# Experts' second product taken half by half, with a semaphore, a scaling and a scatter for each half of y

### Which function is being tuned?

```python
x = x + xattn(_layernorm(x), ctx_1024, ctx_1024, wq, bq, wk, bk, wv, bv)   # x: 16 x 128 x 256
x = x + ffn(_layernorm(x), Wg, bg, W1, b1, W2, b2)

# ffn: 8 experts, top 2, hidden size 1024
gate = softmax(x @ Wg + bg)
topk_scores, topk_idx = top_k(gate, 2)
topk_scores = topk_scores / (sum(topk_scores) + 1e-08)
combine_w = einsum("bsk,bske->bse", topk_scores, one_hot(topk_idx, 8))
for e in range(8):
    h = gelu(x @ W1[e] + b1[e])
    y = h @ W2[e] + b2[e]
    output = output + y * combine_w[..., e:e+1]
```

### What does the change do?

The second product runs over all chunks of the second half, and then over all chunks of the first half. A semaphore `y1_ps` tells that the second half is complete (it is raised by the first matmul of the first half), `y_ps` that the first half is. VectorE scales each half after its own semaphore; in the item that also prepares the next expert's weights, the third of four quarters now lies between the two scalings. Each half has its own scatter semaphore. The scatter of the second half is issued before the one of the first half, and each item copies its row numbers once instead of through three tiles.

```diff
-            def second_product(par, halves, hp):
+            def second_product(par, half, hp):
+                y = ps[:, PT + half, 0:D]
                 for f in range(FC):
                     if f % 2 == 0:
                         pe.wait_ge(h_sb, hp + f // 2 + 3)
-                    for half in halves:
-                        y = ps[:, PT + half, 0:D]
-                        h_hi_f, h_lo_f = (h[:, f, half * P:(half + 1) * P] for h in (hT_hi, hT_lo))
-                        pe.matmul(y, h_lo_f, w2_hi[par][:, f, :], start=(f == 0), stop=False)
-                        pe.matmul(y, h_hi_f, w2_lo[par][:, f, :], start=False, stop=False)
-                        m = pe.matmul(y, h_hi_f, w2_hi[par][:, f, :], start=False, stop=(f == FC - 1))
+                    h_hi_f, h_lo_f = (h[:, f, half * P:(half + 1) * P] for h in (hT_hi, hT_lo))
+                    m = pe.matmul(y, h_lo_f, w2_hi[par][:, f, :], start=(f == 0), stop=False)
+                    if f == 0 and half == 0:
+                        m.then_inc(y1_ps, 1)
+                    pe.matmul(y, h_hi_f, w2_lo[par][:, f, :], start=False, stop=False)
+                    m = pe.matmul(y, h_hi_f, w2_hi[par][:, f, :], start=False, stop=(f == FC - 1))
                 return m
...
                 if may_be_half:
                     with pe.If_ne(second_half, 0):
-                        second_product(par, [1], hp)
-                    second_product(par, [0], hp).then_inc(y_ps, 1)
+                        second_product(par, 1, hp)
                 else:
-                    second_product(par, [0, 1], hp).then_inc(y_ps, 1)
+                    second_product(par, 1, hp)
+                second_product(par, 0, hp).then_inc(y_ps, 1)
...
+            def scale_half(half, k, weight):
+                dve.wait_ge((y_ps, y1_ps)[half], k)
+                dve.wait_ge(put_s[half], k * 16)
+                dve.scalar_tensor_tensor(yw[half][:], ps[:, PT + half, 0:D], weight, b2w[:, half, :],
+                                         ALU.mult, ALU.add).then_inc((y_s, y1_s)[half], 1)
...
                 if next_par is not None:
-                    for j in range(3):
+                    for j in range(2):
                         low_quarter(e, next_par, j)
-                dve.wait_ge(y_ps, k)
                 dve.wait_ge(b2w_s, k)
-                dve.wait_ge(put_s, k * 32)
-                for half in range(2):
-                    m = dve.scalar_tensor_tensor(yw[half][:], ps[:, PT + half, 0:D],
-                                                 cw_now[:, half, bass.ds(e, 1)], b2w[:, half, :],
-                                                 ALU.mult, ALU.add)
-                m.then_inc(y_s, 1)
+                scale_half(1, k, cw_now[:, 1, bass.ds(e, 1)])
+                if next_par is not None:
+                    low_quarter(e, next_par, 2)
+                scale_half(0, k, cw_now[:, 0, bass.ds(e, 1)])
                 if next_par is not None:
                     low_quarter(e, next_par, 3)
...
-            def add_rows():
-                for half in range(2):
-                    pool.indirect_dma_start(out_rows, bass.IndirectOffsetOnAxis(put_idx[:, half:half + 1], 0),
-                                            yw[half][:], None, bounds_check=N - 1, oob_is_err=False,
-                                            compute_op=ALU.add).then_inc(put_s, 16)
+            def add_rows(half):
+                pool.indirect_dma_start(out_rows, bass.IndirectOffsetOnAxis(put_idx[:, half:half + 1], 0),
+                                        yw[half][:], None, bounds_check=N - 1, oob_is_err=False,
+                                        compute_op=ALU.add).then_inc(put_s[half], 16)
...
-            def put_rows(k, col):
-
-                wait_alone(pool, put_s, (k - 2) * 32)
-                wait_alone(pool, put_q, k * 3)
-                pool.tensor_copy(put_idx[:], put_next[:]).then_inc(put_q, 1)
-                wait_alone(pool, put_q, k * 3 + 1)
-                pool.tensor_copy(put_next[:], put_new[:]).then_inc(put_q, 1)
-                wait_alone(pool, put_q, k * 3 + 2)
-                pool.tensor_copy(put_new[:], ids_put[:, bass.ds(col, 2)]).then_inc(put_q, 1)
+            def put_rows(k):
+
+                for half in range(2):
+                    wait_alone(pool, put_s[half], (k - 2) * 16)
+                pool.tensor_copy(put_idx[:], ids_put[:, bass.ds(pool.snap(col_of_put), 2)]).then_inc(put_q, 1)
+                wait_alone(pool, put_q, k - 2)
+                wait_alone(pool, y1_s, k)
+                add_rows(1)
                 wait_alone(pool, y_s, k)
-                add_rows()
+                add_rows(0)
+                pool.reg_mov(col_of_put, col_of_next)
```

More of the change, by code:

```diff
@@ L177, in build_xattn_moe @@
         get_idx = sb("get_idx", [P, 2], I32)
-        put_new = sb("put_new", [P, 2], I32)
-        put_next = sb("put_next", [P, 2], I32)
         put_idx = sb("put_idx", [P, 2], I32)
@@ L295, in build_xattn_moe @@
         h_sb = sem("hidden_pairs_split")
+        y1_ps = sem("second_half_of_y_in_psum")
         y_ps = sem("y_in_psum")
         b2w_s = sem("weighted_bias_done")
+        y1_s = sem("second_half_of_y_scaled")
         y_s = sem("y_scaled")
         cw_moved = sem("cw_moved")
-        put_s = sem("rows_added")
-        put_q = sem("put_queue_moved")
+        put_s = [sem("first_half_rows_added"), sem("second_half_rows_added")]
+        put_q = sem("put_indices_copied")
         block = stack.enter_context(nc.Block())
@@ L400, in _ @@
             total = sp.snap(done)
-            wait_alone(sp, put_s, (total + 1) * 32)
+            for half in range(2):
+                wait_alone(sp, put_s[half], (total + 1) * 16)
         @block.tensor
@@ L677, in first_item @@
                     pe.wait_ge(first_h_act, f + 1)
-                    for half in range(2):
+                    for half, signal in ((1, y1_ps), (0, y_ps)):
                         m = pe.matmul(ps[:, PT + half, 0:D], h_raw[:, f, half * P:(half + 1) * P], w2_raw[0][:, f, :],
                                       start=(f == 0), stop=(f == FC - 1))
-                m.then_inc(y_ps, 1)
+                        if f == FC - 1:
+                            m.then_inc(signal, 1)
             def item(phase, par, may_be_half=True):
@@ L1226, in _ @@
             dve.memset(cw_next[:], 0.0).then_inc(xt_sb, 2)
-            dve.memset(cw_now[:], 0.0).then_inc(y_s, 2)
+            did(dve.memset(cw_now[:], 0.0))
+            dve.memset(yw[1][:], 0.0).then_inc(y1_s, 2)
+            dve.memset(yw[0][:], 0.0).then_inc(y_s, 2)
             dve.memset(h_chunk[:, 0, 0:1], 0.0).then_inc(h_sb, 2)
@@ L1329, in _ @@
             dve.scalar_tensor_tensor(ids_put[:], ids[:], -1.0, ids_f[:], ALU.add, ALU.add).then_inc(lists, 1)
-            dve.wait_ge(y_ps, 1)
-            dve.wait_ge(b2w_s, 1)
-            dve.wait_ge(put_s, 32)
-            for half in range(2):
-                m = dve.scalar_tensor_tensor(yw[half][:], ps[:, PT + half, 0:D], cw_early[:, half, 0:1], b2w[:, half, :],
-                                             ALU.mult, ALU.add)
-            m.then_inc(y_s, 1)
+            def scale_half(half, k, weight):
[3 more added lines that the diff above has]
+                                         ALU.mult, ALU.add).then_inc((y_s, y1_s)[half], 1)
+            dve.wait_ge(b2w_s, 1)
+            for half in (1, 0):
+                scale_half(half, 1, cw_early[:, half, 0:1])
             g = dve.alloc_register("dve_item")
@@ L1435, in _ @@
             settle()
-            pool.memset(yw[0][:], 0.0).then_inc(consts, 1)
+            pool.memset(put_idx[:], SKIP).then_inc(consts, 1)
             def ln1_rstd(part):
@@ L1475, in get_rows @@
                                             ).then_inc(gat, 16)
-            def add_rows():
-                for half in range(2):
-                    pool.indirect_dma_start(out_rows, bass.IndirectOffsetOnAxis(put_idx[:, half:half + 1], 0),
-                                            yw[half][:], None, bounds_check=N - 1, oob_is_err=False,
-                                            compute_op=ALU.add).then_inc(put_s, 16)
-            for rows_of in (put_idx, put_next, put_new):
-                pool.memset(rows_of[:], SKIP).then_inc(put_q, 1)
-            did(pool.memset(yw[1][:], 0.0))
+            def add_rows(half):
+                pool.indirect_dma_start(out_rows, bass.IndirectOffsetOnAxis(put_idx[:, half:half + 1], 0),
+                                        yw[half][:], None, bounds_check=N - 1, oob_is_err=False,
+                                        compute_op=ALU.add).then_inc(put_s[half], 16)
             ln1_rstd(0)
@@ L1491, in _ @@
             add_value_bias(0, 0)
-            pool.wait_ge(put_q, 3)
             settle()
             pool.wait_ge(consts, 1)
-            add_rows()
+            pool.wait_ge(y1_s, 2)
+            pool.wait_ge(y_s, 2)
+            add_rows(1)
+            add_rows(0)
             groups(pool, body)
```

(32 more changed lines are left out.)

### Where does the old version spend its time?

How to read it: one execution, slowest core, us unless ns; L and a number is a source line. 1 busy time by engine, 2 the same in 40 slices (tenths; PEclk the granted TensorE clock), 3 DMA queues, 4 the chain that set the end, 5 groups by cost and what they waited for, 6 DMA issues and landing times.

```text
span 427.2 us, 12701 instructions
## 1 busy us (share of the span) xinstructions
PE 391.6 (92%) x4348; PEld 364.7 (85%) x4349; DVE 295.9 (69%) x825; ACT 233.5 (55%) x497; POOL 182.5 (43%) x246
## 2 busy tenths in 40 slices
PE   3899999989999984999999999999999999999990
PEld 3788888878887863888999999999999999999990
DVE  5468787876787885567757946969595956855550
ACT  3387755646566542427546635767374745744440
POOL 5154111111111113117556755767656665764553
PEclk9999999989999998699999999999999999999996
DMA  7981111111111012038932742545445232131330
GB/s 215 378 286 41 38 39 52 47 44 40 47 37 29 26 29 75 27 101 242 343 58 39 219 67 38 167 109 201 83 129 145 40 54 38 31 50 28 50 50 4
DMA packets 33030, 39.90 MB, mean 93 GB/s; under 512 B 6684, under 2 KB 29160, under 8 KB 32872
## 3 DMA queue, kind: packets, MB, share of 16 engines
q1 hardware_dynamic: 23904, 29.04, 20.8%
q0 software_dynamic: 8448, 10.16, 13.5%
q10 hardware_dynamic: 648, 0.31, 0.3%
HBM read 31.03 MB, written 10.03 MB: 96 GB/s over the span
## 4 chain that ended last, share of the span: by engine, by line
PE 64%; DVE 12%; issue 11%; DMA 5%; POOL 3%; ACT 2%; POOLq 1%; ACTq 0%; DVEq 0%
PE ps L637 8%; PE ps L638 8%; PE ps L642 7%; PE ps L653 7%; PE ps L654 7%; PE ps L655 7%; DMA rows<-token_table,get_idx 4%; DVE negmax L958 4%; PE ps L622 2%; PE ps L669 2%; PE ps L452 2%; PE ps L476 2%; PE ps L485 2%; PE ps L458 2%; PE ps L491 2%
## 5 line engine op out<-in xcount | busy, mean ns | idle before, releaser
L868 ACT ACTIVATE h_chunk<-ps,bias_now 128x256 f32<-128x256 f32 x160 | 75.9, 476 | 100.3 <-PE ps L642 88.5
L1479 POOL DMA_INDIRECT out<-yw,put_idx x44 | 74.4, 1690 | 24.2 <-issue 14.4
L637 PE MATMUL ps<-xT_hi,w_hi 128*128 128x256 f32 x320 | 82.9, 281 | 1.7 <-issue 1.7
L638 PE MATMUL ps<-xT_hi,w_lo 128*128 128x256 f32 x320 | 82.3, 279 | 0.0
L653 PE MATMUL ps<-w_hi,hT_lo 128*128 128x256 f32 x280 | 79.9, 285 | 0.0
L654 PE MATMUL ps<-w_lo,hT_hi 128*128 128x256 f32 x280 | 78.2, 279 | 0.0
L655 PE MATMUL ps<-w_hi,hT_hi 128*128 128x256 f32 x280 | 78.2, 279 | 0.0
L642 PE MATMUL ps<-xT_lo,w_hi 128*128 128x256 f32 x320 | 63.4, 279 | 0.0
L637 PEld LDWEIGHTS ps<-xT_hi,w_hi 128*128 128x128 f32 x320 | 60.0, 188 | 2.5 <-issue 2.5
L638 PEld LDWEIGHTS ps<-xT_hi,w_lo 128*128 128x128 f32 x320 | 60.1, 188 | 0.0
L1357 DVE TENSOR_TENSOR hT_lo<-h_chunk,hT_hi 128x512 fp32r<-128x512 f32 x80 | 55.6, 695 | 2.8
(11 more groups left out here) (198 smaller groups left out, 693.0 us busy)
## 6 DMA issues: line engine op xcount, KB each, us to landing
w_raw<-in_L_ffn_W SPq DMA_DIRECT2D x18, 1024.0 KB, 6.5
ctxT<-in_ctx SPq DMA_DIRECT2D x16, 128.0 KB, 2.2
out<-x SPq DMA_DIRECT2D x16, 128.0 KB, 1.7
token_table<-xn SPq DMA_DIRECT2D x16, 128.0 KB, 1.7
x_all<-in_x SPq DMA_DIRECT2D x1, 1536.0 KB, 9.6
b_bc<-in_L_ffn_b SPq DMA_DIRECT2D x1, 1024.0 KB, 14.8
out<-yw,put_idx POOLq DMA_INDIRECT x44, 3.9
rows<-token_table,get_idx POOLq DMA_INDIRECT x40
```

Source lines behind the costliest of these rows:

```text
L637: pe.matmul(hidden, w_hi[:, c, :], xT_hi[:, c, :], start=(c == 0), stop=False)
L638: pe.matmul(hidden, w_lo[:, c, :], xT_hi[:, c, :], start=False, stop=False)
L868: act.activation(h_chunk[:, f % 4, :], ps[:, HB[f % 4], 0:ITEM], ACT.Gelu_apprx_tanh, bias=bias_now[par][:, f:f + 1]).then_inc(h_act, 1)
L1479: pool.indirect_dma_start(out_rows, bass.IndirectOffsetOnAxis(put_idx[:, half:half + 1], 0), yw[half][:], None, bounds_check=N - 1, oob_is ...
```

### How long did it take before?

| what | value |
|---|---|
| median of 3 runs | 428.52 us (425.75 to 429.62) |
| profiled execution, own time | 428.91 us |
| profiled execution, span | 427.2 us |
| granted TensorE clock, mean | 0.975 of full speed |
| PE busy | 391.6 us (92%) |
| DVE busy | 295.9 us (69%) |
| ACT busy | 233.5 us (55%) |
| POOL busy | 182.5 us (43%) |
| chain that ended last | PE 64%; DVE 12%; issue 11%; DMA 5%; POOL 3%; ACT 2% |

### Faster or slower?

About level: a run takes 0.37% more time than it did.

The changed kernel takes 430.54 us (median of 20 runs, 427.51 to 431.38), the kernel before 428.97 us in the runs beside them. The ratio is 1.0037, with a 95% interval from 1.0019 to 1.0055: slower by 0.8 to 2.4 us. The profiled execution spans 428.0 us (427.2 before).

What follows compares the result with a forecast made beforehand. TensorE was taken to bound the expert stage. Gathers 0.5, one scatter 1.9 and one scaling 0.4 us summed to 2.8 us saved at most, 2.5 likely: 426.0 us forecast, range 423.4 to 428.6 us.

Steps and rivals of the forecast that it cites:

- the change removes no matmul: Expert stage, where TensorE sets the pace: the same matmuls remain, so no time was counted for them.
- Giving VectorE and GpSimd less and earlier work: Expert stage: second half earlier for VectorE and two index copies fewer per item for GpSimd, taken as 0.
- The opening's gathers: Opening of the expert stage, where gathers land late: at most 0.5 us saved, since they wait mainly for transposed rows.
- The tail: After the last matmul: only one scatter left behind it, 1.9 us saved, and one scaling off the path, about 0.4 us.
- The way to slower that the forecast named: Second product: fourth hidden pair needed sooner, VectorE's split 0.5 us late in 15 items, 7.5 us; slower by over 1%: 0.05.

### Why was the prediction wrong?

**The main cause of the slowdown is where the tiles lie in SBUF, and it is shown.** The change removes two small index tiles, which moves the transposed rows and the hidden layer 64 bytes down, and TensorE then takes 0.1 us more for each of the 20 first products (5.75 instead of 5.65 us in most) and 5.78 instead of 5.74 us for a second product with two halves. With the 64 bytes put back and all else of the change kept, both durations return, and the kernel takes 426.57 us beside 428.64 us of the kernel before (ratio 0.9972, 0.9936 to 1.0008). With the tiles moved by the same 64 bytes in the kernel before and no instruction changed, it is slower by a ratio of 1.0047 (1.0020 to 1.0075), as slow as the changed one (1.0037).

**The step that failed was "the change removes no matmul", taken to mean that TensorE's stage keeps its length.** The forecast put the change of that stage at 0, and it was about +3 us. The bound was read rightly: from 300 to 340 us PE is busy 40.00 of 40.00 us before and after. But the number of matmuls was held constant and their duration with it. The stage grew from 226.2 to 229.4 us: 2.3 us in the first products, 0.9 us in the second products with two halves. About 0.4 us of it looks like chance: two products of the profiled execution before ran fast, and which ones do differs between executions. Because the stage has next to no slack, 0.1 us in an item goes to the end undiminished. That the diff dropped two tile declarations was visible, and was priced at nothing.

**Giving VectorE and GpSimd less and earlier work was rightly put at 0 there.** GpSimd's load from 300 to 340 us fell from 23.67 to 21.22 us, and VectorE's waiting for second products before it scales from 37.2 to 18.7 us for the first halves (with 8.8 us for the second halves beside it); PE was busy all through in both kernels, so nothing came of it. The opening's gathers, put at 0.5 us at most, brought nothing either: from 190 to 245 us PE idled 2.4 us, and 2.3 us before.

**The tail was right in its sign and too large: 2.3 us forecast, 0.8 measured (10.3 to 9.6 us from the last matmul to the end).** Two things were missed.

- The sum let the second half's scatter leave while the last matmuls run. The last item has one half only, 3.09 us of matmuls, and VectorE has to split hidden chunks and an xT_lo before it reaches the early scaling at 417.49 us. That half's scatter is issued at 418.81 us, 0.4 us after the last matmul, and GpSimd is busy with it for 1.57 us. The last issue therefore came 1.44 us sooner after the last matmul (3.72 to 2.28 us), not 2.3.
- From the last issue to the end it takes 7.29 us instead of 6.61, since the order of halves was turned: in that item only the first half has real rows, and it is now the later scatter. With only these two scatters in their old order it was 6.6 us again, but the last issue then came 3.24 us after the last matmul and the tail was 9.8 us.

Together 1.44 - 0.68 = 0.76 us. With the tiles at their old place the kernel took 426.57 us, near the 426.0 of the forecast, but that is no proof of its sum: the gain is not clear of zero, and that run's trace shows 0.7 us of it, in the tail, where the forecast had 2.3.

**The way to slower that the forecast named did not happen, and it rested on a misreading of the kernel before.** The forecast took it that the change makes PE run one half at a time, so that it reaches the fourth pair of hidden chunks 18 matmuls after the product's start rather than 36, perhaps before VectorE has split it. But the kernel before already runs the second half through all chunks and then the first half in 14 of the 15 items with two halves; only one interleaves them, and the description of the kernel ahead of the forecast is wrong there too. In the changed kernel PE did not wait at all before the matmuls that open a chunk (0.0 us idle in the group at L653, over all 20 items).

What stays open is the mechanism behind the address. Nor is the effect a simple function of one tile's alignment: with the tiles up to the transposed rows at the changed kernel's addresses and the hidden layer at its old one, the first product took its 5.76 us, but the second fell to 5.53 us for no reason that the trace shows.

### What carries over to other kernels?

A removed or added buffer is a change of every later buffer's address. Where TensorE has no slack, compare the duration of one matmul in stages that the diff does not touch before explaining anything by order or semaphores, and keep the old layout with an unused tile when a change is to be judged for itself. For a tail, look at what the very last item is: here it had one half, VectorE reached the early scaling late, and the new order put its only real rows last.

### What did the runs show of the hardware that was not expected?

With the same instructions, the granted clock at 1.00 and PE busy all through, 48 matmuls of 128x256 with their weight loads took between 5.46 and 5.76 us as the first product, and between 5.53 and 5.83 us as the second, with tile addresses as all that differs between the programs (the second row holds for the changed kernel and for the kernel before with the tiles moved). Each number is that of most items in one profiled execution; smaller tiles next to those named moved with them:

| transposed rows moved by | hidden layer moved by | first product, us | second product, us |
|---|---|---|---|
| 0 (before) | 0 | 5.65 | 5.74 |
| -64 bytes | -64 | 5.75 | 5.78 |
| -64 | 0 | 5.76 | 5.53 |
| 0 | -64 | 5.65 | 5.78 |
| +64 | +256 | 5.70 | 5.74 |
| +128 | +320 | 5.46 | 5.83 |

In the kernel before the transposed rows begin at a multiple of 256 bytes and the hidden layer 128 bytes past one; all these places are multiples of 64 bytes. The Trainium skill, "SBUF — State Buffer", section "Operand start alignment", asks only that an operand start at a multiple of its element size, and says that its runs timed nothing; every place here keeps that rule, and the runs add that the time differs among them by 5%. Why it does is not settled. Nor does the address settle the pace by itself: in the kernel before one first product took 5.44 us and one second product 5.53 us, without any change.

A scatter whose rows are all out of bounds still costs GpSimd 1.55 to 1.57 us to issue, as does one with real rows; from such an issue to the end of the kernel it was 6.6 us, from one with real rows 7.3 us (7.4 us with the bytes put back).
